# Attention-value matmuls of two neighbouring key groups issued together in a fused attention and mixture kernel

**Profile.** The page is one execution under the profiler, slowest core; times in us unless marked ns, Lnnn a source line. Parts: engine busy times, 40 slices in busy tenths (PEclk is TensorE's granted clock), DMA queues, the critical chain, the costliest instruction groups (busy, mean ns, idle before and its releaser), DMA issues.

```text
span 1276.9 us, 26197 instructions
## 1 busy us (share of the span) xinstructions
PE 1078.3 (84%) x6722; PEld 757.6 (59%) x6748; DVE 706.6 (55%) x1607; ACT 786.4 (62%) x1838; POOL 493.4 (39%) x915
## 2 busy tenths in 40 slices
PE   3658799999999999999988999999356737999990
PEld 3524455555555555555535888888334536888880
DVE  7766566776666676677644444434488911111114
ACT  3426677877888787787764555555465504656553
POOL 4048773333333323333241333333314772333333
PEclk9879999999999999999989999999767977999995
DMA  9921100000000000000033111111530112211116
GB/s 201 171 47 43 34 32 1 2 0 0 0 0 0 0 0 0 0 0 0 2 132 86 46 45 43 45 44 36 171 115 27 49 51 60 54 49 45 52 33 197
DMA packets 70862, 61.04 MB, mean 48 GB/s; under 512 B 7980, under 2 KB 61264, under 8 KB 70803
## 3 DMA queue, kind: packets, MB, share of 16 engines
q1 hardware_dynamic: 61494, 43.06, 14.6%
q0 software_dynamic: 8640, 16.93, 4.1%
q10 hardware_dynamic: 672, 0.36, 0.1%
HBM read 31.83 MB, written 29.41 MB: 48 GB/s over the span
## 4 chain that ended last, share of the span: by engine, by line
PE 67%; POOL 10%; issue 6%; ACT 5%; SPq 4%; DVE 4%; DMA 3%; ACTq 0%; POOLq 0%
PE psum L1341 11%; PE psum L1225 10%; PE psum L1322 10%; PE psum L1282 10%; POOL sorted_rows L1464 8%; PE psum L1211 5%; PE psum L1133 5%; PE psum L1135 4%; PE psum L1134 4%; PE psum L1305 3%; ACT pT L1040 2%; ACT kz L1008 2%; SPq L434 2%; PE psum L1285 2%; SPq L427 2%
## 5 line engine op out<-in xcount | busy, mean ns | idle before, releaser
L729 DVE TENSOR_REDUCE mpart<-psum 128x4 f32<-128x512 f32 x576 | 364.1, 686 | 176.4 <-PE psum L1285 98.3
L1040 ACT ACTIVATE pT<-psum 128x512 f32<-128x512 f32 (+3 forms) x768 | 338.6, 499 | 130.0 <-PE psum L1341 123.0
L1341 PE MATMUL psum<-qm,kz 128*128 128x512 f32 (+2 forms) x768 | 289.4, 406 | 9.7 <-ACT pT L1040 8.6
L1541 POOL TENSOR_SCALAR_AFFINE_SELECT pT<-pT 128x128 f32<-128x128 f32 x512 | 150.3, 304 | 336.3 <-ACT pT L1040 330.8
L1282 PE MATMUL psum<-kz,qs 128*128 128x512 f32 x576 | 236.2, 426 | 15.0 <-ACT qs L1011 11.8
L1488 POOL DMA_INDIRECT expert_rows<-yo,destf x142 | 137.8, 970 | 281.8 <-ACT yo L939 171.3
L1341 PEld LDWEIGHTS psum<-qm,kz 128*128 128x128 f32 x768 | 140.4, 191 | 75.9 <-ACT pT L1040 58.1
L1322 PE MATMUL psum<-pT,Vs 128*32 128x512 f32 (+3 forms) x1536 | 164.4, 500 | 14.6 <-POOL pT L1541 14.5
L1282 PEld LDWEIGHTS psum<-kz,qs 128*128 128x128 f32 x576 | 107.9, 190 | 111.2 <-DVE mpart L729 79.6
L634 DVE TENSOR_TENSOR gl<-psum,gh 128x128 fp32r<-128x128 f32 x142 | 41.4, 292 | 229.0 <-ACT gh L914 229.0
L1464 POOL DMA_INDIRECT sorted_rows<-rows,slot_i x128 | 129.6, 1012 | 74.9 <-issue 36.2
(11 more groups left out here) (213 smaller groups left out, 1653.6 us busy)
## 6 DMA issues: line engine op xcount, KB each, us to landing
sorted_rows<-pad_rows SPq DMA_DIRECT2D x2, 4615.0 KB, 42.2
xg<-sorted_rows SPq DMA_DIRECT2D x142, 65.0 KB, 1.8
yback<-expert_rows SPq DMA_DIRECT2D x16, 512.0 KB, 7.4
wst<-in_W SPq DMA_DIRECT2D x4, 1024.0 KB, 6.3
expert_rows<-yo,destf POOLq DMA_INDIRECT x142, 2.2
xres<-in_x SPq DMA_DIRECT2D x4, 512.0 KB, 8.7
sorted_rows<-rows,slot_i POOLq DMA_INDIRECT x128, 2.3
vraw<-in_w SPq DMA_DIRECT2D x1, 2048.0 KB, 11.7
```

What stands on the lines that cost most here:

```text
L729: nc.vector.reduce_max(mpart[:, :, i, jt], psum[:, bank, :].rearrange("p (j k) -> p j k", j=HPG), AX).then_inc(sem("ring_vec"), 1)
L1040: nc.scalar.activation(pT[:, (g % 4) * HPG + j, 0:width], psum[:, bank, skip:skip + width], ACT.Exp, scale=HD ** -0.5).then_inc(sem("exp_d ...
L1341: nc.tensor.matmul(psum[:, 4 + (NB * n + u) % SCORES, 0:width + skip], kz[n % 2][:, j, jt * P:(jt + 1) * P], qm[n % 2][:, q0 - skip:q0 + w ...
L1541: nc.gpsimd.affine_select(out=blk, in_=blk, compare_op=ALU.is_ge, fill=0.0, base=0, pattern=[[1, P]], channel_multiplier=-1).then_inc(sem( ...
```

**Starting point.**

- time, median of 3 runs: 1278.61 us (1278.09 to 1279.27)
- the profiled execution: span: 1276.9 us
- busy over the span: TensorE, VectorE, ScalarE, GpSimd: 84%, 55%, 62%, 39%
- busy in 300 to 400 us, in the attention loop: TensorE, VectorE, ScalarE, GpSimd: 99.15, 68.47, 79.13, 32.15 us
- granted TensorE clock in 300 to 400 us: 1.00
- busy in 120 to 200 us, an early part: TensorE, VectorE, ScalarE, GpSimd: 69.94, 49.19, 56.45, 57.32 us

**Reference program.**

```python
q, k, v = split_heads(...), split_heads(...), split_heads(...)   # B=4, 16 heads, S=1024, 8
scores = jnp.einsum('bhqd,bhkd->bhqk', q, k) / jnp.sqrt(jnp.float32(HEAD_DIM))
scores = jnp.where(causal, scores, -jnp.inf)
attn = jax.nn.softmax(scores, axis=-1)
ctx = jnp.einsum('bhqk,bhkd->bhqd', attn, v)
...
x = x + _L0_attn_ref(xn, ...) + _L0_ffn_ref(xn, ...)
```

**Modification.** TensorE issues `pv` for two neighbouring groups one behind the other after every eighth unit, and no longer for one group after every fourth. The last two groups of an iteration are issued at unit 3 of the next one, where the last had been at unit 1. ScalarE's copies of the outputs and the transposes of their second half are placed some units later. The number of matmuls and of columns is unchanged.

```diff
--- before.py
+++ after.py
@@ -286,7 +286,7 @@
                     given += 1
                 if u == 6 and nxt:
                     units.append((u, ("k", 1)))
-                if u == 7 and n >= 1:
+                if u == 10 and n >= 1:
                     units.append((u, ("o", 1)))
                 if u == 27 and n >= 0:
                     units.append((u, ("o", 0)))
@@ -1039,9 +1039,9 @@
                         bank = 4 + (NB * n + u) % SCORES
                         nc.scalar.activation(pT[:, (g % 4) * HPG + j, 0:width], psum[:, bank, skip:skip + width],
                                              ACT.Exp, scale=HD ** -0.5).then_inc(sem("exp_done"), 1)
-                    if u == 3 and n >= 1:
+                    if u == 6 and n >= 1:
                         take_outputs(n - 1, turn, 1)
-                    if u == 20 and n >= 0:
+                    if u == 22 and n >= 0:
                         take_outputs(n, turn, 0)
                     if u == 12 and n + 2 < NIT:
 
@@ -1342,9 +1342,11 @@
                                          kz[n % 2][:, j, jt * P:(jt + 1) * P],
                                          qm[n % 2][:, q0 - skip:q0 + width],
                                          start=True, stop=True).then_inc(sem("b_full"), 1)
-                    if u == 1 and n >= 1:
+                    if u == 3 and n >= 1:
+                        pv(n - 1, turn, NGROUPED - 2)
                         pv(n - 1, turn, NGROUPED - 1)
-                    if n >= 0 and u % HPG == HPG - 1 and u > HPG:
+                    if n >= 0 and u % (2 * HPG) == HPG - 1 and u > HPG:
+                        pv(n, turn, u // HPG - 2)
                         pv(n, turn, u // HPG - 1)
                     for w in fills.get(u, ()):
                         ring_fill_signal(n, turn, w, cn)
@@ -1358,6 +1360,7 @@
             for _, w in FRONT:
                 ring_fill_signal(-2, None, w, cf)
             attention_iterations(pe, body)
+            pv(NIT - 1, None, NGROUPED - 2)
             pv(NIT - 1, None, NGROUPED - 1)
             ce = Count(NIT, None)
             for _, w in BACK:
```

**Estimate beforehand.** TensorE was taken to bound the attention loop: 2.0 us saved less 0.9 and 0.2 given back, net 0.9 us an iteration; 14 x 0.9 = 12.6 us, 1278.6 - 12.6 = 1266 us, 8 times in 10 between 1251 and 1281.

**Outcome.** Change in run time: +2.5%.

The changed kernel takes 1311.26 us (median of 4 runs, 1307.92 to 1314.1) against 1278.35 us for the kernel before (4 runs beside it, 1277.81 to 1279.27): ratio 1.0251, 95% interval 1.0225 to 1.0278. It is slower by 2.5%. Its profiled execution took 1307.92 us; the records span 1306.2 us, 29.3 us more than before.

A forecast was written before the change was run, and what follows sets the result against it.

The forecast's parts named there:

- TensorE sets the pace of the loop: Attention loop: TensorE bounds it, busy 99.15 us from 300 to 400 us, against 79.13 for ScalarE.
- Six crossings save 2.0 us, 0.34 us each: Steps between full-width matmuls and pv: six of twelve go, at 0.34 us each, saving 2.0 us an iteration.
- The pause at unit 10 gives back 0.9 us: Unit 10's score waits for ScalarE, its copies no longer covered by the pv behind unit 7: 0.9 us an iteration lost.
- The eight-unit stretches give back 0.2 us more: Eight-unit stretches where ScalarE and VectorE are slower than TensorE: 0.2 us an iteration lost.
- The strongest way to the other side: Longer waits at unit 10, units 36 to 43 and long stretches: 2.5 us an iteration against 2.0 saved, 1287 us.
- Fourteen iterations, the first ones waiting for GpSimd: First and last iterations wait for GpSimd (12.3 us) and ScalarE (7.9 us), so the gain counts 14 times, not 16.

**Why the prediction was wrong: the saving was right, the waits were four times as large.**

Four words first. A unit is one score matmul of TensorE and its exponential on ScalarE; an iteration of the attention loop has 48. A pv is the multiplication of the exponentials of four units by the values. The kz copies are ScalarE's four copies of the keys for the next iteration, 2.42 us together. A crossing is TensorE's step from full-width matmuls into a pv and back.

The main cause: TensorE runs at most three units ahead of ScalarE, and the single pv steps were the work that it did while ScalarE copied or VectorE reduced. Pairing them saved 1.9 to 2.0 us of TensorE's time an iteration and made about 4.2 us of new waits. The kernel went from 1278.35 to 1311.26 us. With only the keys' transposes and ScalarE's kz copies moved beside the first pair, it took 1279.55 us, where the kernel before took 1274.95 beside it: the ratio fell from 1.0251 to 1.0044.

The prediction expected 0.9 + 0.2 = 1.1 us of new waits an iteration against 2.0 us saved. Both of these terms failed, the second by a factor of twelve.

- **TensorE sets the pace of the loop.** Right in its direction and misleading in its use. TensorE was busy for 99.15 of 100 us, ScalarE for 79.13, and from this it was taken that ScalarE has room. With ScalarE's kz copies shortened the kernel before still gained 0.87 us of 35.57 an iteration, of which the trace showed a wait of 0.39 or 0.47. The Trainium skill, "Trainium Kernel Development and Optimization", section Performance Expectations, calls matmul busy time a bad metric for how close a kernel is to roofline, because matmuls are pipelined; the 0.87 us under a busy share of 99% agree that it is a poor measure.
- **Six crossings save 2.0 us, 0.34 us each.** Right. Where the trace shows no wait, an iteration's stretch with one crossing less is 0.31 to 0.34 us shorter. The Trainium skill, "TensorEngine Tiling (Array Packing)", section Tiling Modes, says that changing the tiling mode drains TensorE; the 0.33 us of a change to 32-column matmuls and back agree with it, though no run here shows how much of them is draining.
- **The pause at unit 10 gives back 0.9 us.** The mechanism was right, the size too small: 1.75 us. Unit 10 waits for the exponential that ScalarE takes behind the kz copies. In the kernel before, unit 10 came 4.96 or 5.03 us after unit 4, and 5.15 us after it in the changed one, so ScalarE's chain of exponentials, output copy and kz copies set that time in both. What TensorE does in between fell by a pv with the steps into and out of it (0.99 us and 0.30 us) and by the transposes of the outputs (0.35 us), which the change also moved, from unit 7 to unit 10 and so behind the wait; the prediction left the transposes out. The pv and the transposes came after the wait instead: units 10 to 12 went from 1.68 to 2.97 us. With the first pair alone taken apart, 0.86 us an iteration came back. The transposes alone were not put back, so their 0.35 us are read from the trace and not tested. The place of the output copy on ScalarE was suspected too and cleared: put back, it changed 0.12 us.
- **The eight-unit stretches give back 0.2 us more.** This is the step that failed worst: 2.45 us. It was reckoned from rates, ScalarE's 0.51 us a unit against TensorE's 0.47, as though a gap of rates were spread evenly. The waits come where an extra task of another engine falls into a stretch without a pv. TensorE's own time of a stretch is taken here from the kernel before with short kz copies, less 0.32 us a pair; what the changed kernel takes above it, less what the kernel before already waited, is 0.42 us at units 12 to 20, 0.10 at 20 to 28, 0.49 at 28 to 36, 0.75 at 36 to 44, and 0.70 at 44 to 4. Waits of TensorE in the changed kernel at units 0, 16, 34 and 41 show what it waits for:

```profile
562.67 0.50 PE L1341 MATMUL psum<-qm,kz 128*128 128x512 f32 x1 [0.46 <-ACT pT L1040]
575.74 0.50 PE L1341 MATMUL psum<-qm,kz 128*128 128x512 f32 x1 [0.18 <-ACT pT L1040]
589.84 0.65 PE L1305 MATMUL psum<-cst,tk 128*128 128x128 f32 x4 [0.17 <-DVE mpart L729]
596.40 0.63 PE L1305 MATMUL psum<-cst,tq 128*128 128x128 f32 x4 [0.24 <-DVE tq L744]
```

  Unit 0 waits behind ScalarE's last copy of the queries, unit 16 behind two casts of ScalarE, the keys' transposes of unit 34 for VectorE's row maxima, and the transposes of unit 41 for the maxima that close an iteration; ScalarE's two copies of the queries stand at units 36 and 38. Which task causes each is read from these waits and not tested one by one. What is tested: with nearly all of ScalarE's and VectorE's work in the loop cut short, 1.5 us were gone from units 28 to 44. In that run units 12 to 20 kept 4.67 of 4.72 us, and the two casts were not shortened; units 44 to 4 kept 4.68 of 5.08, and what holds the rest there is left open.
- **The strongest way to the other side.** It named the right places, unit 10, units 36 to 43 and VectorE in the long stretches, with 2.5 us an iteration. The runs showed 4.2. The chance of slower was put at 0.16 only.
- **The clock** was in no term. In three of the twelve iterations of the loop that were profiled the granted clock fell from 1.00 to 0.50 (2.4 to 1.2 GHz) for 3.4 us, each time 0.6 to 1.4 us after the wait of 2.2 us had ended, and each cost 1.64 us: 4.9 us of the 29.3. The other nine had the same wait and kept their clock. With the kz copies beside the pair, and no wait above 0.5 us, it did not fall in these iterations.
- **Fourteen iterations, the first ones waiting for GpSimd.** Of small weight. In the first two TensorE waited 3.8 us for GpSimd and no longer 11.4, but 5.1 us for ScalarE and no longer 1.1; they became 2.0 us shorter.

Net: 2.3 us longer an iteration instead of 0.9 us shorter. The 2.45 us of the stretches outside units 4 to 12 use up the saving by themselves, and the 1.75 us at unit 10 come on top; this is why the kernel with the kz copies moved was still 0.6 us an iteration slower than the one before.

**What to carry to other kernels.**

Before bunching small steps of the bounding engine, look at what runs beside each of them: such a step may be what covers another engine's copy, and the number of buffers (three banks of scores here) says how long the bounding engine can go without it. Follow the slower engine's chain between two fixed points; if its length equals the time that passes (5.0 us before and 5.15 after, here), work taken out in between saves nothing, and work put behind it is paid in full. If steps are bunched, move the long tasks of the other engines beside the bunch: one such move brought the loss down from 2.5% to 0.4%.

**What was not expected of the hardware.**

- A busy share of 99% on TensorE, with matmul ends that are modelled, had 0.87 us of every 35.57 us as waits; only the kernel without the long copies showed it.
- The clock fell to half for 3.4 us after a wait of 2.2 us: TensorE had been busy for 1.39 of the 3.5 us before it. A pair of pv that takes 1.65 us from start to start at the full clock then took 3.14 (304.15 to 307.29 us). In the loop of the kernel before, with waits of 0.4 to 0.5 us, it never fell.
- Shortening ScalarE's four kz copies from 512 to 32 columns each took them from 2.42 to 0.84 us together. Worked out from these two figures, an estimate: 0.18 us of a copy do not depend on its width.
